# Other PSUM banks and another order for the small products of wide attention, and another order of the feed-forward's output quarters

## The diff under test

The wide run now has four banks. Banks 6 and 7 take the query and key products, mixes and denominators; banks 4 and 5 of the row products also take value and output products, input transposes and, by step, the transposes of the negative maxima. `choose` sets the bank. Two waits are added: an item in bank 4 or 5 waits until the maxima of this step's row products have been reduced, and the first row product of a step waits until the items of the step before in those banks are out. The transposes of the negative maxima move on TensorE and ScalarE directly behind the query and key products. In the feed-forward the second and third output quarter swap banks, the first waits for the tenth product's result only ahead of its own tenth matmul, and the first product of a following batch waits for two of the output quarters before it, no longer for four.

```diff
+        QUARTER = (0, 2, 1, 3)
...
-            pe.wait_ge(s.sem("ot"), after(b, NF, NF))
+            pe.wait_ge(s.sem("ot"), after(b, NF, NF - 1))
             for t in range(TB):
                 for c in range(NF):
-                    last = nc.tensor.matmul(M.bank[t][:, 0:D], v["OT"][c][:, t * P:t * P + P], v["wo"][:, c, :], start=c == 0, stop=c == NF - 1)
+                    if t == 0 and c == NF - 1:
+                        pe.wait_ge(s.sem("ot"), after(b, NF, NF))
+                    last = nc.tensor.matmul(M.bank[QUARTER[t]][:, 0:D], v["OT"][c][:, t * P:t * P + P], v["wo"][:, c, :], start=c == 0, stop=c == NF - 1)
...
+                if new if u == 9 else now:
+                    items += [(f"negm{(u + 1) % 10}", n + 1 if u == 9 else n)]
                 if u in (2, 3, 4, 5) and old:
                     items += [(f"y{u - 2}", n - 1)]
...
+            def choose(self, name, u):
+
+                if name[0:2] in ("V0", "V1", "V2"):
+                    return {"V0": (2, 1), "V1": (3, 2), "V2": (2, 3)}[name[0:2]][int(name[3]) % 2]
+                if name[0:4] == "negm":
+                    return 3 if u in (2, 3, 4, 5) else 2 if u == 6 else 0
+                if name[0:3] == "mix":
+                    return 1 if u < 2 else 0
+                if name[0:3] == "den":
+                    return 0 if u < 2 else 1
+                if name[0] == "y":
+                    return 2
+                return {"Q": 0, "K": 1, "T0": 2, "T1": 3, "T2": 1, "C0": 2, "C1": 3}[name if name[0] in "TC" else name[0]]
+
+            def wait_free(self, pe, item, n):
+
+                Turns.wait_free(self, pe, item, n)
+                if self.place[item, n][0] >= 2:
+                    self.wait(pe, "max", min(4 * (self.period[item, n] + 2), 40 * self.N))
+
+            def wait_rows(self, pe, U):
+
+                for bank in (2, 3):
+                    self.wait(pe, f"free{bank}", self.upto[U - 2][bank] if U - 2 in self.upto else 0)
...
             if qb == 0:
                 r.wait(pe, "cast", 2 * U + 2)
+                r.wait_rows(pe, U)
...
                     if qk:
                         w_QK_rest(pe, r, m, w)
+                    if u < 9 and now:
+                        w_negm_pe(pe, r, n, u + 1)
+                    if u == 9 and new:
+                        w_negm_pe(pe, r, n + 1, 0)
                     if u in (2, 3, 4, 5) and old:
                         w_y_pe(pe, r, n - 1, u - 2)
...
                     elif b > s.first:
-                        pe.wait_ge(s.sem("ysum"), after(b, TB, j - 1))
+                        pe.wait_ge(s.sem("ysum"), b * TB - 2 + 2 * j)
...
-        runs = {0: WideRun("r0", stages[0:2], M.XB, 10, then=stages[2]), 3: Run("r3", stages[3:5], M.NX, 20, then=stages[5], led=True),
+        runs = {0: WideRun("r0", stages[0:2], [M.bank[6], M.bank[7], M.bank[4], M.bank[5]], 10, then=stages[2]), 3: Run("r3", stages[3:5], M.NX, 20, then=stages[5], led=True),
```

More of the change, by code:

```diff
@@ L363, in out_dve @@
                 dve.wait_ge(s.sem("y"), after(b, TB, t + 1))
-                nc.vector.tensor_tensor(M.ysum[:, t % 2, :], M.bank[t][:, 0:D], M.bo_row[:, :], ALU.add).then_inc(s.sem("ysum"), 1)
+                nc.vector.tensor_tensor(M.ysum[:, t % 2, :], M.bank[QUARTER[t]][:, 0:D], M.bo_row[:, :], ALU.add).then_inc(s.sem("ysum"), 1)
                 dve.wait_ge(s.sem("ysum"), after(b, TB, t + 1))
@@ L380, in __init__ @@
                 self.sems, self.name, self.banks = {}, name, banks
-                self.place = {}
+                self.place, self.period, self.upto = {}, {}, {}
                 count = [0] * len(banks)
@@ L385, in __init__, with choose @@
                         for item in self.step_items(n, i):
-                            bank = len(self.place) % len(banks)
+                            bank = self.choose(item[0], i)
                             self.place[item] = (bank, count[bank])
+                            self.period[item] = steps * n + i
                             count[bank] += 1
+                        self.upto[steps * n + i] = tuple(count)
+            def choose(self, name, i):
+                return len(self.place) % len(self.banks)
             def sem(self, what):
@@ L458, in step_items @@
                     items += [(f"V0_{2 * u - 16}", n + 1), (f"V1_{2 * u - 16}", n + 1)]
-                if new if u == 9 else now:
-                    items += [(f"negm{(u + 1) % 10}", n + 1 if u == 9 else n)]
                 if u == 7 and feeds:
@@ L798, in wide_pe @@
                         w_V_pe(pe, r, n + 1, 2 * u - 16)
[L799 to L802, removed]
                     if u == 7:
@@ L835, in wide_act @@
                         w_QK_act(act, r, m, w, "K")
+                    if u < 9 and now:
+                        w_negm_act(act, r, n, u + 1)
+                    if u == 9 and new:
+                        w_negm_act(act, r, n + 1, 0)
                     if u in (0, 1) and now:
@@ L844, in wide_act @@
                         w_V_act(act, r, n + 1, 2 * u - 16, 1)
[L845 to L848, removed]
                     if u == 7:
```

## The computation

```python
def _L0_xattn_ref(x, context, ...):          # 20 heads of 64, DFF = 1280
    def cross_attention(x, ctx, wq, wk, wv, wo, bo):
        q, k, v = ...                        # (B, 20, 512, 64) each
        scores = jnp.einsum('bhnd,bhmd->bhnm', q, k) * SCALE
        attn = jax.nn.softmax(scores, axis=-1)
        out = jnp.einsum('bhnm,bhmd->bhnd', attn, v)
        return jnp.einsum('bnf,fe->bne', out, wo) + bo
    def geglu_ff(x, w1, b1, w2, b2):
        h = jnp.einsum('bne,ef->bnf', x, w1) + b1
        a, gate = (h[..., :DFF], h[..., DFF:])
        return jnp.einsum('bnf,fe->bne', a * jax.nn.gelu(gate), w2) + b2
    x = cross_attention(layer_norm(x, g1, be1), layer_norm(x, g1, be1), ...) + x
    x = cross_attention(layer_norm(x, g2, be2), context, ...) + x
    return geglu_ff(layer_norm(x, g3, be3), ...) + x
x = _L0_xattn_ref(...)   # wide: 20 heads of 64; attention, cross-attention, feed-forward
x = _L1_xattn_ref(...)   # narrow: 20 heads of 16; attention, cross-attention, feed-forward
x = _L2_xattn_ref(...)   # gated cross-attention on 32 tokens
x = _L3_xattn_ref(...)   # narrow cross-attention
```

## Baseline

| | |
|---|---|
| Time, median of 3 runs | 3395.97 us (3394.31 to 3396.9) |
| The profiled execution's own time | 3394.05 us |
| Its span in the profile | 3392.3 us |
| TensorE matmul busy | 3226.7 us (95%) |
| VectorE busy | 1737.1 us (51%) |
| ScalarE busy | 1482.4 us (44%) |
| GpSimd busy | 805.2 us (24%) |
| Granted TensorE clock, mean | 0.991 |

### Profiler output for the unedited kernel

The page is one execution under the profiler, slowest core; times in us unless marked ns, Lnnn a source line. Parts: engine busy times, 40 slices in busy tenths (PEclk is TensorE's granted clock), DMA queues, the critical chain, the costliest instruction groups (busy, mean ns, idle before and its releaser), DMA issues.

```text
span 3392.3 us, 39112 instructions
## 1 busy us (share of the span) xinstructions
PE 3226.7 (95%) x15478; PEld 1461.7 (43%) x15478; DVE 1737.1 (51%) x2568; ACT 1482.4 (44%) x1983; POOL 805.2 (24%) x620
## 2 busy tenths in 40 slices
PE   7999999999999999999999999999998999989997
PEld 3334344443434343444554344444443555643443
DVE  2645445454555555552223676777772222656664
ACT  3544444445454444441111555666662112326664
POOL 2535445444444444542000000000000000000000
PEclk9999999999999999999999999999999999989999
DMA  3000000000110000000000000000002001000000
GB/s 111 21 16 17 19 16 20 22 16 13 37 39 22 16 19 16 16 26 20 1 0 30 1 1 1 30 11 6 1 22 64 1 0 32 1 5 6 13 9 16
DMA packets 37285, 62.32 MB, mean 18 GB/s; under 512 B 7025, under 2 KB 24945, under 8 KB 36209
## 3 DMA queue, kind: packets, MB, share of 16 engines
q1 hardware_dynamic: 37104, 59.82, 5.9%
HBM read 57.19 MB, written 2.62 MB: 18 GB/s over the span
## 4 chain that ended last, share of the span: by engine, by line
PE 87%; ACT 6%; DVE 5%; issue 2%; POOL 0%; DMA 0%; ACTq 0%; DVEq 0%; POOLq 0%
PE bank L561 8%; PE bank L477 8%; PE bank L1555 8%; PE bank L1092 7%; PE bank L703 5%; PE bank L348 5%; PE bank L639 5%; PE bank L1025 4%; PE bank L1217 3%; PE bank L675 3%; PE bank L642 3%; PE bank L1242 2%; PE bank L1145 2%; PE bank L499 2%; DVE heads L1050 2%; PE bank L1560 2%
## 5 line engine op out<-in xcount | busy, mean ns | idle before, releaser
L510 DVE TENSOR_REDUCE heads<-bank 128x2 f32<-128x1024 f32 x320 | 392.3, 1226 | 658.5 <-PE bank L499 658.5
L1050 DVE TENSOR_REDUCE heads<-bank 128x1 f32<-128x512 f32 x960 | 597.9, 682 | 236.0 <-PE bank L1038 235.1
L547 POOL TENSOR_TENSOR heads<-heads,probs 128x1024 f32<-128x1024 f32 x160 | 389.2, 2433 | 12.5
L533 ACT ACTIVATE probs<-bank 128x1024 f32<-128x1024 f32 x320 | 327.7, 1024 | 129.7 <-PE bank L486 129.4
L543 POOL TENSOR_TENSOR heads<-probs 128x1024 f32<-128x1024 f32 x80 | 191.1, 2389 | 767.0 <-ACT probs L533 767.0
L477 PE MATMUL bank<-heads 64*128 64x512 f32 x1280 | 335.7, 602 | 0.1
L1025 PE MATMUL bank<-heads 32*128 32x512 f32 x1920 | 295.1, 625 | 25.2 <-ACT weights L1063 10.3
L561 PE MATMUL bank<-probs,values 128*64 128x512 f32 x1280 | 292.3, 598 | 8.9 <-ACT heads L650 4.4
L1555 PE MATMUL bank<-hT,weights 128*128 128x512 f32 x640 | 288.7, 601 | 5.6 <-DVE ysum L364 4.1
L1063 ACT ACTIVATE weights<-bank 128x1024 f32<-128x1024 f32 x236 | 228.7, 1021 | 93.5 <-PE bank L1025 91.4
L1038 PE MATMUL bank<-heads 32*128 32x512 bf16 x960 | 213.6, 386 | 27.0 <-DVE heads L1050 7.6
(11 more groups left out here) (205 smaller groups left out, 4765.4 us busy)
## 6 DMA issues: line engine op xcount, KB each, us to landing
heads<-in_wqk SPq DMA_DIRECT2D x40, 320.0 KB, 2.9
heads<-in_wqk SPq DMA_DIRECT2D x40, 256.0 KB, 2.6
weights<-in_L_xattn_w_ff SPq DMA_DIRECT2D x3, 1600.0 KB, 7.3
weights<-in_L_xattn_ff_w SPq DMA_DIRECT2D x3, 1600.0 KB, 7.4
ctx_in<-in_ctx SPq DMA_DIRECT2D x12, 384.0 KB, 3.6
weights<-in_L_xattn_qkv_q SPq DMA_DIRECT2D x2, 1632.0 KB, 7.6
weights<-in_L_xattn_wo SPq DMA_DIRECT2D x2, 1600.0 KB, 11.5
x_res<-in_x SPq DMA_DIRECT2D x4, 640.0 KB, 12.7
```

The source lines that it names most:

```text
L510: nc.vector.tensor_reduce(v["negm"][:, U % 2, qb, :].rearrange("p (g k) -> p g k", g=2)[:, :, 0], M.ROWS[:, :, :], AX.X, ALU.max, negate=T ...
L533: nc.scalar.activation(v["probs"][:, kb, :, :], M.COLS[kb % 2][:, :, :], ACT.Exp, scale=float(r.work[n][0].prm["dh"]) ** -0.5).then_inc(r. ...
L547: nc.gpsimd.tensor_tensor(ps, ps, pr[:, k, :, :], ALU.add).then_inc(r.sem("part"), 1)
L1050: nc.vector.tensor_reduce(v["negm"][:, tile, qb, 32 * h + at:32 * h + at + 1], r.bank_of(item, m)[:, :], AX.X, ALU.max, negate=True).then_ ...
```

## Expected

The prediction took TensorE, busy 95% of the span at a near-full clock, as the bound, so only its stops count. It summed 39.7 + 7 + 5 − 3 = 48.7, rounded to 48 us less: 3348 us, range 3335 to 3372.

## On the chip

Change in run time: -1.8%.

The changed kernel took 3334.64 us (median of 4 runs, 3332.85 to 3336.34), the kernel before 3395.97 us beside it. The ratio is 0.982 with a 95% interval of 0.9803 to 0.9837. The sign and the kind of the gain were forecast, but 48 us were forecast and 61.3 us came.

What follows compares the result with a forecast made beforehand.

Steps and rivals of the forecast that it cites:

- The main cause: Wide stages: value products, input transposes, maxima transposes and mixes stop for copies out of two shared banks; 39.7 us would go.
- the sum for the wide attention: Wide attention: 39.7 us of shown stops plus 7 for output products, less 3 for bank reuse, 43.7 us less.
- sixteen output products: Cross-attention: weight loads idle 0.72 us for the query's copy against a usual 0.24; sixteen places, estimated 7 us less.
- Steps 0 and 1: Wide attention, third part of the values: early transposes in the query's bank, most steps already stopping there; counted 0.
- Steps 2 to 5: Wide attention, output products: 7 us less for their weight loads, and 1.2 us from mixes in the first work.
- Step 7: Wide attention, input transposes: their stops and those of the maxima's transposes behind them would go, 7.6 us less.
- Step 6: Wide attention, the mix: 3.2 us less, part of 4.4 us forecast for all mixes without naming steps.
- The 3 us taken off: Value steps: the second value pair reuses a bank after one pair, estimated 0.2 us in 16 places, 3 us added.
- The feed-forward: Feed-forward: first product's wait for the last output quarter, 4.1 us, and about 1 us at the first output, given back.
- The rivals: Each wide step's first row product or early transposes stop 0.8 us, 64 us over 80 steps, 3412 us; chance of slower 0.05.

## Review

### Why the sign was right and the size too small

**The main cause was named rightly.** In the kernel before, the value products, input transposes and output products took turns in the two PSUM banks of the query and key products, and TensorE stopped at each until ScalarE had copied a bank out. With the row products' banks open to them, these stops nearly all went; the prediction had all of them there, but one product of each second value pair and the third input transpose still stand in the key's bank, so late in the step that its copy is out. That is shown and not only read: with the new banks and the old order the kernel took 3334.2 us, with both 3334.64 us. With the new banks and only two waits put back in each value step, for the key's copy and for the copy of the negative maxima, it took 3360.17 us, 26.0 us more. In the profiles, 25.3 us of it lie in the fourteen value steps behind the first mix; all other steps kept their length but one, the last work's step 8, whose mix took 1.7 us longer at a lower clock.

**The order of the transposes was no part of the gain.** The prediction did not separate the new banks from the new order. The new order alone, in two banks, took 3429.88 us against 3394.32 us: it needs the four banks, and they do not need it. In detail it moves time: with the order the steps with input transposes are 3.3 us shorter in sum, the value steps and those with the third part of the values 3.0 us longer.

**The step that failed is the sum for the wide attention.** The prediction took 39.7 us of idle time in front of matmuls, added an estimate of 7 us for sixteen output products whose stop shows only in front of the weight load, and took off 3 us for a bank used again after one pair: 43.7 us. The lengths of the steps, from one copy of a mix to the next, became 52.0 us less in the profile. The fault is one of method: a stop was counted by the idle time shown in front of a matmul, and where none was shown it was counted as nothing or, for the output products alone, as an estimate. By terms:

- Steps 0 and 1 were counted as zero, as "most of those steps stopped there already with another product". They gave 3.9 us. The page shows no idle matmul there, or next to none. These are the weight loads of such a step in the cross-attention before the change (PEld, [idle before]); L686 is the third part of the values, L518 the transposes, L561 the mix:

```profile
1032.55 0.73 PEld L686 LDWEIGHTS bank<-weights,cT 128*128 128x128 f32 x4 [0.72 <-ACT heads L650]
1033.69 0.73 PEld L686 LDWEIGHTS bank<-weights,cT 128*128 128x128 f32 x4 [0.41 <-ACT heads L650]
1034.61 0.42 PEld L518 LDWEIGHTS bank<-ident,heads 128*128 128x128 f32 x4 [0.19 <-ACT values L695]
1035.28 0.20 PEld L561 LDWEIGHTS bank<-probs,values 128*64 128x64 f32 x4 [0.25 <-ACT values L695]
```

  After the change one of the four waits is left:

```profile
997.78 0.42 PEld L552 LDWEIGHTS bank<-ident,heads 128*128 128x128 f32 x4 [0.72 <-ACT heads L684]
998.17 1.60 PEld L720 LDWEIGHTS bank<-weights,cT 128*128 128x128 f32 x8
1000.10 0.20 PEld L595 LDWEIGHTS bank<-probs,values 128*64 128x64 f32 x4 [0.33 <-issue]
```

  From the first of these loads to the mix's it was 2.73 us (1035.28 − 1032.55) and is 2.32 us (1000.10 − 997.78): 0.41 us less in a step with no idle matmul to show for it.
- Steps 2 to 5 were counted with 8.2 us, 7 of them for the output products in the cross-attention and 1.2 for waits of mixes in the first work, and gave 10.1 us. The cross-attention's sixteen steps gave 6.0. The estimate took the load's 0.72 us less a usual gap of 0.24, which is 0.48, and each gave 0.37 to 0.38. The first work's four steps gave 1.6, and the twelve other self-attention steps, counted as nothing, gave 2.5, about 0.21 us each.
- Step 7, with the input transposes, was counted with the 7.6 us shown and gave 10.2: 1.52 us in each of the four without context transposes, where 1.0 us of idle time was shown, and 1.03 us in each of the four with them. In those the first context transposes wait 0.8 to 1.0 us for ScalarE's copy, 0.2 us before, which the prediction did not count. Step 6 was counted with 3.2 us and gave 4.2.
- The 3 us taken off did not come. In a value step of the cross-attention after the change, the second pair of value products starts 3.11 us behind the first one in step 8 and 3.06 in step 9; in the self-attention, with two more part products of 0.86 us, it is 4.69 us, with no wait shown. Two such products are 1.72 us and the differences 1.58 and 1.63, which leaves 0.14 and 0.09 us for a wait in the cross-attention's eight value steps, about 1 us in all. This is an estimate; no wait is shown.

**In the other direction, not every place paid.** Two of the sixteen value steps lie in the warm-up ahead of the first mix, whose copy starts at 72.65 us after the change and at 72.62 us before: what was saved there was lost again, to a later wait of 2.0 us instead of 1.0 and to a granted clock of 0.95 instead of 0.98 over the first 73 us. The 14 others gave 1.86 us each, 26.0 us. And the last work's step 8 became 2.45 us longer, of which the last section tells.

**The feed-forward was right in sum by two errors, and so by luck.** 5 us were forecast, 4.1 us from the idle time shown ahead of each batch's first product and about 1 us at the first output quarter. The six places between two batches gave 1.21 us each, 7.3 us. About 0.84 us of each came at the first product, in front of which 0.68 us of idle time was shown: it starts 0.27 us behind the last output matmul and no longer 1.11. The rest came at the first quarter and within the quarters, where nothing was shown. The last batch's quarters gave 1.07 us more, where 0.9 us was shown. But the two stretches of the trace from a feed-forward's first product became only 2.4 and 1.2 us shorter, since part of them ran at a lower clock: the second one's first product took 6.25 us instead of 3.67, and the end of the first one had a granted clock of 0.64 over 12.6 us instead of 0.72 over 12 us.

**The rivals.** The prediction named, as the way to a slower kernel, a stop of 0.8 us in each of the 80 steps, at the first row product behind the new waits or at the early transposes. It is not in the trace: the transposes idled 1.8 us in all after the change, and in front of the 640 matmuls of the row products TensorE idled 4.8 us after the change and 2.9 us before.

**What is left of the miss.** By the spans of the two profiled executions the kernel is 57.7 us faster, by the medians 61.3 us. The 3.6 us between them are the choice of the two executions. The forecast was a sum of 48.7 us, rounded to 48. The wide sum was short by 8.3 us, and 48.7 and 8.3 make 57.0 of the 57.7; the other terms came out in sum only by the luck described for the feed-forward. The range's lower end stood 13 us under the forecast time, so the wide sum alone would have stayed inside; the 3.6 us on top of it put the time 0.4 us below.

The Trainium skill, "Perfetto Trace Analysis", section "Tensor Engine Instruction (MATMUL, LD_WEIGHTS)", says that the profile's end of a matmul is an estimate from its size and not observed. The trace goes with that, as idle time shown in front of a matmul is counted from such an end: a first product that shows 0.68 us gave back 0.84 us from start to start, and steps that show nothing gave back 0.41 us.

### What to carry to other kernels

Look at which bank each small product waits for before looking at the order of the products: two more banks, free for half of a step, gave 52.0 of the 57.7 us between the two profiles here, and a new order in two banks cost 35.6 us. Size a stop of TensorE not only by the idle time in front of its matmul but also by the starts of the matmuls and weight loads around it, held against a place without the stop, and take off the places in a warm-up that waits for something else. When an item is moved ahead in a chain of copies, follow all items behind it to the copies that they will wait for.

### What the runs showed of the hardware that was not expected

**The same matmuls at half the clock, after two short stops.** In the last work's step 8, where no value products stand, TensorE is idle 1.42 us and 0.68 us, close together, and then makes the mix. Matmuls of the changed kernel there:

```profile
1472.60 0.63 PE L552 MATMUL bank<-ident,heads 128*128 128x128 f32 x4 [1.42 <-DVE heads L544]
1473.90 5.35 PE L595 MATMUL bank<-probs,values 128*64 128x512 f32 x16 [0.68 <-ACT nmT L558]
```

The mix took 5.35 us where the same mix took 3.65 us before. Busy time of PE, PEld, DVE, ACT and POOL, then the granted clock, in three stretches of two microseconds:

```profile
1472.00:1474.00 2.00, 0.73 (x6) 0.52 (x8) 2.00 (x3) 0.59 (x1) 2.00 (x1) 1.00 0.01 4
1474.00:1476.00 2.00, 2.00 (x8) 0.73 (x10) 1.74 (x3) 0.00 (x0) 1.92 (x2) 0.69 0.00 0
1476.00:1478.00 2.00, 2.00 (x6) 0.49 (x4) 0.00 (x0) 0.00 (x0) 1.88 (x4) 0.50 0.00 0
```

0.50 is 1.2 GHz of 2.4 GHz. The step took 14.97 us against 12.52 before: 0.68 us for the new stop, as transposes and mix now share a bank, and 1.7 us for the clock. With the new banks and the old order the stops were the same, 1.42 and 0.68 us, the clock stayed at 1.00 and the mix took 3.65 us:

```profile
1471.13 0.63 PE L552 MATMUL bank<-ident,heads 128*128 128x128 f32 x4 [1.42 <-DVE heads L544]
1472.43 3.65 PE L595 MATMUL bank<-probs,values 128*64 128x512 f32 x16 [0.68 <-ACT nmT L558]
```

In the kernel with the new banks, the old order and the two waits put back, the clock fell again behind stops of 1.42 and 0.67 us, to 0.69 over 5 us. So these stops alone do not decide whether the clock falls; what does was not tried and stays open. In the second feed-forward it hit the very first product, which took 3.67 us before and 6.25 us after the change, with an idle time of 1.52 us in front of both:

```profile
2575.00 3.67 PE L1555 MATMUL bank<-hT,weights 128*128 128x512 f32 x8 [1.52 <-issue]
```

```profile
2517.48 6.25 PE L1589 MATMUL bank<-hT,weights 128*128 128x512 f32 x8 [1.52 <-issue]
```

So a change that moves later work can win or lose a few microseconds in places that it does not touch: here the mean granted clock was 0.989 after and 0.991 before, and with the feed-forward's part alone the stretch behind the second feed-forward's last product took 6.5 us longer than before, at a clock of 0.96 instead of 0.97.

The Trainium skill, "TensorE: Matmul & The Clock Gate", section "A second HAM failure mode: psum-queue depth-cycling", tells of a bf16 kernel in which short idle times between groups of matmuls, from cycling through PSUM banks, made the clock swing. In this kernel they did not for the most part: from 73 to 1544 us the kernel before had its stops for bank copies, 25.3 us at the value products alone, and the granted clock of that stretch was 1.00.
